# Handing one more of sixteen scan inputs from VectorE to ScalarE, and reordering the makers

### Which function is being tuned?

```python
def step(h, inp):
    u_t, d_t, B_t, C_t = inp
    dA = jnp.exp(d_t[..., None] * As)
    h = h * dA + (d_t * u_t)[..., None] * B_t[:, :, None, :]
    y = jnp.einsum('bkcn,bkn->bkc', h, C_t)
    return (h, y)
```

### What was edited?

The maker string gives state 11 to GpSimd, state 12 to ScalarE. GpSimd still makes four inputs of a group, VectorE six in place of seven, ScalarE six in place of five. The schedule of ScalarE's pieces is spread anew, with pieces for state 15 now at steps 13 and 14. BT, the table of B's columns, holds six columns in place of five, and the second copy that fills it takes two columns (states 12 and 15).

```diff
-MAKER = "PDADPDADPDADPDAA"
-BY_SCALAR = (2, 6, 10, 14, 15)
+MAKER = "PDADPDADPDAPADAA"
+BY_SCALAR = (2, 6, 10, 14, 12, 15)
 LAST_D = 13
 SCALED = {15: ((2, 0, 3),), 0: ((2, 3, 8),), 2: ((6, 0, 2),), 4: ((6, 2, 8),), 6: ((10, 0, 5),),
-          8: ((10, 5, 8), (14, 0, 3)), 10: ((14, 3, 8),), 12: ((15, 0, 6),), 13: ((15, 6, 8),)}
+          8: ((10, 5, 8), (12, 0, 3)), 10: ((12, 3, 8),), 11: ((14, 0, 2),), 12: ((14, 2, 8),),
+          13: ((15, 0, 4),), 14: ((15, 4, 8),)}
...
-                    a.activation(BT[:, PREP[i], :, :, 4], cols[:, :, :, 15], ACT.Copy).then_inc(s_bt, 1)
+                    a.activation(BT[:, PREP[i], :, :, 4:6], cols[:, :, :, 12:16:3], ACT.Copy).then_inc(s_bt, 1)
```

### Where does the old version spend its time?

How to read it: one execution, slowest core, us unless ns; L and a number is a source line. 1 busy time by engine, 2 the same in 40 slices (tenths; PEclk the granted TensorE clock), 3 DMA queues, 4 the chain that set the end, 5 groups by cost and what they waited for, 6 DMA issues and landing times.

```text
span 1926.8 us, 17754 instructions
## 1 busy us (share of the span) xinstructions
PE 1565.4 (81%) x5004; PEld 777.9 (40%) x5005; DVE 1454.7 (75%) x1570; ACT 1082.8 (56%) x1960; POOL 1312.1 (68%) x501
## 2 busy tenths in 40 slices
PE   5866878878887876987578888888888659999997
PEld 2323433434433432632333443443443345555554
DVE  5578999999999968457799999999998662333322
ACT  3776777777777742378576777877775311111110
POOL 1448999999999971045799999999998121222221
PEclk9877999999999997897799999999999869999999
DMA  3184335434434341216634534443432471111110
GB/s 118 52 274 181 127 110 168 133 97 154 137 98 132 109 142 38 75 38 240 217 100 132 167 112 125 141 129 102 139 102 95 184 285 35 45 45 46 49 49 14
DMA packets 107360, 228.15 MB, mean 118 GB/s; under 512 B 18302, under 2 KB 31137, under 8 KB 103440
## 3 DMA queue, kind: packets, MB, share of 16 engines
q1 hardware_dynamic: 102160, 213.02, 33.9%
q0 software_dynamic: 5120, 14.21, 2.4%
HBM read 184.13 MB, written 44.60 MB: 119 GB/s over the span
## 4 chain that ended last, share of the span: by engine, by line
PE 44%; DVE 22%; POOL 15%; issue 11%; ACT 4%; DMA 2%; SPq 1%; DVEq 0%; POOLq 0%; ACTq 0%
DVE arena L916 15%; POOL arena L473 13%; PE psum L1202 11%; PE psum L1340 10%; PE psum L1359 5%; PE psum L1138 3%; DVE arena L892 2%; PE psum L1228 2%; POOL arena L458 2%; PE psum L1176 2%; PE psum L1155 2%; PE psum L1268 1%; PE psum L1287 1%; PE psum L1350 1%; PE psum L1215 1%
## 5 line engine op out<-in xcount | busy, mean ns | idle before, releaser
L473 POOL TENSOR_TENSOR arena<-arena 128x1536 f32<-128x1536 f32 x256 | 877.9, 3450 | 39.9 <-ACT arena L704 26.0
L1202 PE MATMUL psum<-arena,ident 128*128 128x512 f32 x1536 | 719.3, 620 | 68.4 <-POOL arena L473 68.1
L916 DVE TENSOR_TENSOR_SCAN arena<-psum,arena 128x512 f32<-128x512 f32 x528 | 615.0, 1232 | 0.0
L695 ACT ACTIVATE psum<-arena 128x512 f32<-128x512 f32 x528 | 363.5, 690 | 268.5 <-DVE arena L916 251.7
L1202 PEld LDWEIGHTS psum<-arena,ident 128*128 128x128 f32 x1536 | 296.4, 199 | 456.7 <-issue 329.1
L916 DVE TENSOR_TENSOR_SCAN arena<-arena,psum 128x512 f32<-128x512 f32 x240 | 282.3, 1234 | 39.5 <-PE psum L1228 36.3
L1228 PE MATMUL psum<-ident,arena 128*128 128x128 f32 x960 | 153.6, 294 | 148.8 <-DVE arena L916 148.6
L672 ACT ACTIVATE arena<-arena 128x192 f32<-128x192 f32 x640 | 234.6, 439 | 0.0
L458 POOL TENSOR_TENSOR arena<-arena 128x1536 f32<-128x1536 f32 x64 | 220.4, 3444 | 0.0
L892 DVE TENSOR_TENSOR arena<-psum,arena 128x1536 f32<-128x1536 f32 x112 | 194.3, 1735 | 20.6 <-ACT psum L680 18.0
L1340 PE MATMUL psum<-arena 128*128 x480 | 203.7, 561 | 0.0
(11 more groups left out here) (161 smaller groups left out, 1480.5 us busy)
## 6 DMA issues: line engine op xcount, KB each, us to landing
arena<-bc_dram SPq DMA_DIRECT2D x864, 128.0 KB, 3.0
step_dram<-arena SPq DMA_DIRECT2D x16, 1536.0 KB, 9.1
arena<-step_dram SPq DMA_DIRECT2D x32, 768.0 KB, 7.9
arena<-in_x SPq DMA_DIRECT2D x8, 1536.0 KB, 10.3
arena<-in_w SPq DMA_DIRECT2D x6, 1876.0 KB, 10.7
t_dram<-arena SPq DMA_DIRECT2D x16, 386.0 KB, 3.9
arena<-in_w SPq DMA_DIRECT2D x4, 1536.0 KB, 14.0
z_dram<-arena SPq DMA_DIRECT2D x2, 1536.0 KB, 5.1
```

Source lines behind the costliest of these rows:

```text
L473: g.tensor_tensor(x, x, Cs[c % C_RING][:, None, :].to_broadcast([P, CG, HALF]), ALU.mult)\
L695: a.activation(dA[e % 2], steps[g % 2][0][:, j, :], ACT.Exp, scale=A[:, KORDER[kk], j, n:n + 1]).then_inc(s_dA, 1)
L916: v.tensor_tensor_scan(x, decay, given, 0.0 if first else state[:, n, j:j + 1], ALU.mult, ALU.add).then_inc(s_scan, 1)
L1202: ins = pe.matmul(bank[j], ident[:, :], X3[c % RING][:, j, :], start=False, stop=(n == NS - 1), skip_group_check=True)
```

### How long did it take before?

| what | value |
|---|---|
| median of three runs | 1929.01 us |
| the profiled execution's own time | 1928.56 us |
| its span | 1926.8 us |
| busy over the span: PE / DVE / ACT / POOL | 1565.4 / 1454.7 / 1082.8 / 1312.1 us |
| busy in a 71 us stretch of scans (353 to 424 us): PE / DVE / ACT / POOL | 56.50 / 68.58 / 52.82 / 69.69 us |
| granted clock of PE in that stretch | 1.00 |
| ScalarE's scaling pieces (L672) | 640 of 439 ns, 234.6 us busy |

### Faster or slower?

Slower: a run takes 0.94% more time than it did.

Six runs of the changed kernel have a median of 1948.72 us (1943.77 to 1952.6), and six of the kernel before, beside them, 1927.78 us (1923.73 to 1929.32). The ratio is 1.0094, with a 95% interval of 1.0077 to 1.0111: the change made the kernel slower by 0.9%. The medians are 20.9 us apart, and the ratio stands for about 18 us. The profiled execution of the changed kernel took 1943.94 us, at the lower end of its runs, and its span is 1942.1 us, 15.3 us over the 1926.8 us of before.

The account below looks back on a forecast made before the run. GpSimd and VectorE, nearly tied, bound the scan stages; only GpSimd's waits could go. Removing all 18.2 us gives a ceiling of 1911 us; with about a third staying or returning, the gain is about 12 us: 1917 us, range 1909 to 1930.

Parts of the forecast that it names:

- GpSimd and VectorE are nearly tied, and only GpSimd's waits can be won or lost: Scan stages: VectorE busy 68.2 us a group, GpSimd 68.6; GpSimd's work stays untouched, so only its waits can be removed.
- VectorE is relieved of 27.8 us: Scan stages: 16 inputs of 1.735 us leave VectorE, 27.8 us in all, bringing it to 66.5 us a group.
- VectorE's lead over GpSimd should absorb most of that: Scan stages: VectorE's lead should absorb most of one more transpose wait a group and state 15's pieces about 1 us late.
- TensorE has over 14 us of room in 71 us: Each group: TensorE, which gets the added transposes, has over 14 us of room in 71 us, as does ScalarE.
- The pieces for state 15 come about 1 us too late: State 15's last pieces, now made at step 14: about 1 us late, estimated from 0.44 us pieces and 1.2 us scans.
- The way to the other side: Late pieces and transposes stall VectorE 2.5 us beyond the 1.7 freed a group; GpSimd loses 8 us: 1937 us; slower 0.12.
- GpSimd's waits outside the starts of the two pairs: Before products with C: 10.9 + 7.3 = 18.2 us removable by a faster VectorE; 18.7 us at the pairs' starts stay.

### Why was the prediction wrong?

The prediction was 1917 us, a gain of 12 us; the changed kernel took 1948.72 us against 1927.78 us, a ratio of 1.0094 (1.0077 to 1.0111).

**The main cause.** The transposes for the new ScalarE input, state 12, stand in TensorE's stream behind the sum of state 9. That sum waits for GpSimd's product of state 9, which the change also moved one input (3.4 us) later, by giving state 11 to GpSimd. So TensorE sat idle with the transposes behind a sum that could not start, VectorE waited 0.9 to 4.8 us at state 12 in each of the 16 groups, 32.0 us in all where before it had no transposes to wait for, and GpSimd, which has the most work, waited 22.1 us at state 12 over the 16 groups where it had waited 3.3 us. Moving two of the three blocks' transposes ahead of that sum, and nothing else, brought the kernel to 1927.24 us, 21.5 us less. With GpSimd's input moved to state 11 but state 12 made by VectorE, so that the sum was late and no transposes stood behind it, the kernel took 1930.38 us, no slower than before (ratio 1.0007, 0.9989 to 1.0024). So the place of the transposes behind the late sum is shown as the cause. That the same place would cost nothing if product 9 came on time is read from the timelines; no run shows it. A sixth ScalarE input at state 11 in place of 12 took 1947.9 us all the same, with GpSimd's waits at states 13 and 14 at 13.9 us and only 2.2 us at state 12: there the sums of states 8 to 11 stood ahead of the transposes of state 14. No run tested that reading.

Point by point:

- *GpSimd and VectorE are nearly tied, and only GpSimd's waits can be won or lost.* This held. GpSimd's work stayed (1098.3 and 1097.1 us), and its wait before the products rose by 14.6 us while the span rose by 15.3 us.
- *VectorE is relieved of 27.8 us.* In the trace it lost 27.7 us of work. But its wait for the transposes rose by 40.8 us, from 36.3 to 77.1 us. The prediction named that wait, with its 36.3 us, and did not ask what decides it. Before the change 30.4 of the 36.3 us stood at state 14, where GpSimd lost only 0.5 us at that state and its neighbours, so VectorE's lead did absorb them. The step that failed is the claim that this would hold for the new input too, "VectorE's lead over GpSimd should absorb most of that". At state 12 VectorE waited 32.0 us and GpSimd 22.1 us. VectorE has little lead where the transposes it needs stand behind a sum that follows GpSimd's own product three states back: its lead is set by GpSimd there, by way of TensorE.
- *TensorE has over 14 us of room in 71 us.* True and beside the point: in the group 200 us into the run TensorE was idle, not overloaded, for 2.40 us just before the late sum. Room in an engine's share says nothing of what its stream holds back. The Trainium skill, in "PSUM — Partial Sum Buffer", section "Engine vs sequencer instructions", says that TensorE's matmuls start and complete in program order. The traces here agree: TensorE did not begin the transposes of state 12 until that sum was done, at 203.51 us, though ScalarE's pieces had ended at 195.5 us and VectorE had freed the first bank at 199.8 us; with two blocks moved ahead of the sum they began at 199.72 us.
- *The pieces for state 15 come about 1 us too late.* VectorE hardly felt it: its waits for transposes at state 15 were 0.2 us in all, and none of its waits was put down to ScalarE's pieces or decays. In the group at 200 us the last of the pieces ended at 214.3, and the transposes that began at 215.69 had waited for VectorE's scans; in two of the 16 groups TensorE's weight load for them waited 0.8 us for the pieces. With every sum halved and ScalarE's work unchanged the kernel took 1931.76 us.
- *The way to the other side: late pieces and extra transposes stall VectorE, of which 8 us reach GpSimd, 1937 us.* The kind of chain, extra transposes that stall VectorE, was right; its place was not, and its 8 us were less than half of the loss (20.9 us between the medians): at state 12 the stall was sized at nothing, since only the schedule of pieces was followed, not the queue on TensorE.
- *The prediction's sum had no term for the clock.* In four of the 16 groups of the profiled execution the granted clock was at half (1.2 GHz) for part or all of the sum of state 9, after TensorE had stood idle for 2.4 to 3.6 us, and the sum took 4.54 to 5.49 us, not 2.84 us. GpSimd's waits there were 4.17, 4.14, 2.14 and 2.13 us, against 1.11 to 1.12 us and 0.40 to 0.72 us in groups with the 2.84 us sum: some 9 of the 22.1 us, by an estimate from these differences. The clock made the stall longer and did not make it. Over the whole kernel sums at half clock, with over 0.8 us for a matmul, were no more frequent than before (12 against 16 of 256), and in the kernel with the late sum and no transposes behind it 10 of the 16 sums of state 9 were slow without a loss. The Trainium skill, "TensorE: Matmul & The Clock Gate", section "HAM oscillation — how this bites in real kernels", tells of TensorE stepping down to half clock when it waits between bursts of work. These rows agree in part, with GpSimd's product as the thing waited for: waits of 2.41 and 2.45 us were met both ways, the first with a 2.84 us sum and the second with one of 4.54 us.

The forecast gain did not come even with the stall removed. The prediction put GpSimd's waits outside the starts of the two pairs at 18.2 us and hoped to remove 12 us of them. In the traces they were 18.2 us before, 36.7 us in the changed kernel, and 20.2 us with two blocks of the transposes moved ahead of the sum. There VectorE had 27.7 us less work and 27.6 us more waiting for transposes: 11.5 us more at state 10, 8.7 us more at state 14 (39.1 against 30.4 us), and 6.2 us at state 12. At state 14 the transposes stand behind the sums of states 10 and 11 and the transposes of du. No run took these waits away alone, so why the gain stayed out is not shown beyond them.

### What carries over to other kernels?

Before work is handed to an engine with room, write down what stands ahead of the new instructions in every in-order stream that they pass, and which engine releases each of those; the wait of the new work is that chain, not the load. When an instruction is put off behind one that waits for the bottleneck engine, the consumer's lead over the bottleneck shrinks or is gone. And when work is moved ahead in such a stream, move only the part whose inputs are ready: two of three blocks ahead gained 21.5 us, all three ahead lost 43 us. In that kernel's timeline the third waited for a scan of VectorE and held the sums, and the next transposes, behind it.

### What did the runs show of the hardware?

- The transposes run at both clock levels: four of 128x128 in f32 took 0.66 us where the granted clock was full, and 1.12 us at half.
- Less work on TensorE lowered its clock: with 256 of 512 columns in each sum the mean granted clock was 0.844, against 0.924.
- Almost equal idle times of TensorE before the sum of state 9 were met both by a fall to half clock (2.45 us, at 270.8 us) and by none (2.41 us, at 692.1 us). GpSimd's wait at state 12 was 2.14 us in the first and 0.41 us in the second. With state 12 made by VectorE an idle time of 3.58 us, before 341.7 us, was followed by a full granted clock.
- Half clock on TensorE can cost nothing: with state 12 made by VectorE, 10 of 16 sums of state 9 took 4.1 to 5.5 us, and the kernel took 1930.38 us, as before.
